# A pre-norm decoder layer on eight cores: queries and keys from two sign arrays, the value scales moved by GpSimd's DMA

## Chip, cores and metric

One Trainium2 chip, eight NeuronCores. Every core runs the same program on two of the sixteen sequences (2 x 64 tokens, so 128 tokens fill the 128 partitions). The metric is the device time in microseconds of the slowest core. Engines: TensorE (PE; PEld is its weight load), VectorE (DVE), ScalarE (ACT), GpSimd (POOL) and SyncE (SP), which issues the loads. The profile shows one execution of the slowest core, here core 3.

## What is computed

```python
x = x + self_attention(layernorm(x))      # causal, 16 heads of 16
x = x + cross_attention(layernorm(x), ctx)  # 16 heads of 128, keys and values from ctx
x = x + ffn(layernorm(x))                 # base layer, a shared and two of six routed low-rank experts

def bitlinear(x, w):                      # qkv and projection of the self attention
    s = 127 / max(|x|) per token;   xq = clip(round(x * s), -128, 127) / s
    t = 1 / mean(|w|);              wq = clip(round(w * t), -1, 1) / t     # -1, 0 or 1, times mean(|w|)
    return xq @ wq.T
```

In the cross attention `q` and `k` are scaled by the inverse root of their mean square per head (with gains `gq`, `gk`), and its output goes through `Wo`. The weight scale of the self attention's `w_qkv` is one mean over all three of its parts, so no query can be made before all three have arrived.

## The kernel before

The program is written by hand, engine by engine: each engine runs its own list in the order of the code, and semaphores hold an instruction until what it needs is there. Nothing reorders the lists. SyncE issues all loads in one queue at the start (L296 to L314).

**Ternary weights.** VectorE makes the two thresholds from the sum of magnitudes (`low_threshold`, `high_threshold`), then for part 0 (queries), 1 (keys) and 2 (values) one operation `below` (L538, 1 where the weight is under the low threshold, into `minus`) and one operation `ternary` (L553, 1 where it is over the high one, less `minus`). Queries and keys go into `wqkT`, which spreads each head's 16 channels over 32 rows with zeros between. TensorE multiplies them by the quantised tokens `xqT` (L970, eight matmuls each for queries and keys) behind eight matmuls that only keep it busy (`warm(WARM_TERNARY)`, L844).

**Token scales.** `a_deq` holds one scale per token, so per partition (L641). Between the query and the key matmuls TensorE turns it into a row (L978, into `a_row`, for the keys) and copies it to both partition halves (L981, eight passes of one column). ScalarE copies that to `a_both` (L453), and with it scales the value tokens into `vbd` (L462). On ScalarE the `vbd` scaling stands ahead of the exponentials of the self attention (L468). GpSimd's list has nothing between the constants of the start and `keys_squared(0)` (L352), which waits for the first keys of the cross attention.

**Banks.** The cross attention passes its tiles through eight banks of PSUM. `RING` lists the fills of three of them in order (`c`: keys by token, `v`: values, `k`: keys by channel, `o`: values times `Wo`, `p`: transposed probabilities); ScalarE reads them all, in that order. `LATE` lists the fills of two others, which VectorE reads. A fill waits until the bank's last content was read.

**Projection.** Around the self attention's projection (L1063) TensorE runs the `values` matmuls (L867) between steps that wait for others: the transposes of the quantised output `oq` (L1057), the projection, the transposes of the next norm's input `xc2` (L1073), then `value_outputs(0)` (L892) while ScalarE copies `xc2T` (L488), then `queries(0)` (L903).

**Cross attention, second half.** `query_squares(1)` (L912) waits for ScalarE's squares of the last queries. ScalarE makes eight exponentials (`cross_numerators`, L431) per half; VectorE divides by their sums (L756, L758), and TensorE transposes the result (L936).

**Feed-forward.** VectorE adds the residual (L784), takes the mean (L787), subtracts it into `xc3` (L789), takes the variance (L790, L792); ScalarE makes the first inverse root (L513, L515) and VectorE refines it in three steps (`newton`, L528 to L532). TensorE transposes `xc3` (L1115), VectorE copies the result at once (L795), and the router's logits follow (L1121, L805).

Of the kernel before, what the change touches and what calls it, by code (L numbers as in the profile page):

```python
# [27 lines left out]
P = 128  # L28
# [15 lines left out]
E = 6  # L44
# [17 lines left out]
def decoder_block(nc, x, ctxT, w_selfT, w_projT, Wk, Wv, Wo, Wq, g2, ffn_w, ffn_low, ffn_bias, out):  # L62
    with ExitStack() as stack:
# [9 lines left out]
        def flat(t):  # L73
# [33 lines left out]
        minus = sb("minus", [P, 4, KT * DIM], BF16)  # L107
        wqkT = sb("wqkT", [P, 2, KT, HEADS, ROWS], BF16)
# [102 lines left out]
        (wsum_r, wsum_half_r, wtot_mm, wtot_r, low_r, high_r, wmean_r, minus_r, wT_r, ptot_mm, wpT_r) = sems(  # L211
            "wsum_r wsum_half_r wtot_mm wtot_r low_r high_r wmean_r minus_r wT_r ptot_mm wpT_r")
# [26 lines left out]
        RING = "c0 c1 c2 c3 v0 v1 v2 v3 o0 k0 k1 k2 k3 o2 o5 p1 o7".split()  # L239
# [17 lines left out]
        LATE = "o1 p0 o3 o4 o6".split()  # L257
# [64 lines left out]
        def _(pool):  # L322
# [3 lines left out]
            pool.memset(wqkT[:, 1], 0.0)  # L326
# [34 lines left out]

            keys_squared(0)
# [17 lines left out]
        def _(act):  # L380
# [72 lines left out]
            act.activation(a_both[:], small[:, 2 * P:2 * P + PAIR], ACT.Copy).then_inc(a_both_r, 1)  # L453
# [4 lines left out]
            act.wait_ge(a_both_r, 1)  # L458
# [22 lines left out]
            read("v0")  # L481
            act.wait_ge(oq_tp, 1)
            act.activation(flat(oqT[:]), at[1][:].bitcast(BF16)[:, 0:KT * P], ACT.Copy).then_inc(oqT_r, 1)
            keys_rms(0)
            read("v1")
            read("v2")
            act.wait_ge(xc2_tp, 1)
            act.activation(flat(xc2T[:]), small[:, 0:KT * P], ACT.Copy).then_inc(xc2T_r, 1)  # L488
            read("v3")
# [21 lines left out]

            act.wait_ge(c_mv_r, 1)
# [12 lines left out]
        def _(dve):  # L525
# [7 lines left out]

            def below(i):

                dve.wait_ge(low_r, i // 3 + 1)
                raw = wp_raw[:] if i == 3 else w_raw[:, i]
                dve.tensor_scalar(minus[:, i], flat(raw), below_at[:, i // 3:i // 3 + 1], None, ALU.is_lt).then_inc(  # L538
                    minus_r, 1)

            def ternary(i):

                dve.wait_ge(high_r, i // 3 + 1)
                dve.wait_ge(minus_r, i + 1)
                if i < 2:
                    dst = wqkT[:, i].rearrange("p k h r -> p (k h) r")[:, :, 0:HD]
                    src = w_raw[:, i].rearrange("p k (h d) -> p (k h) d", d=HD)
                    low = minus[:, i].rearrange("p (k d) -> p k d", d=HD)
                elif i == 2:
                    dst, src, low = flat(wvT[:]), flat(w_raw[:, i]), minus[:, i]  # L550
                else:
                    dst, src, low = flat(wpT[:]), flat(wp_raw[:]), minus[:, i]
                dve.scalar_tensor_tensor(dst, src, above_at[:, i // 3:i // 3 + 1], low, ALU.is_gt,  # L553
                                         ALU.subtract).then_inc(wpT_r if i == 3 else wT_r, 1)
# [29 lines left out]
            def late_read_out(fill):  # L584
                dve.wait_ge(late_full, LATE.index(fill) + 1)
                i = int(fill[1])
                dst = flat(VWo[:, i]) if fill[0] == "o" else flat(PTb[:, 0:HP // 2, :])
                dve.tensor_copy(dst, late_bank(fill)[:]).then_inc(late_read, 1)  # L588

            dve.memset(warm_in[:], 0.0).then_inc(warm_r, 1)  # L590
            dve.memset(wqkT[:, 0], 0.0).then_inc(wzero_r, 1)
# [178 lines left out]
            late_read_out("o1")  # L770
# [4 lines left out]
            cross_shift(1)  # L775
            late_read_out("p0")
            late_read_out("o3")
            cross_probs(1)
            late_read_out("o4")
# [14 lines left out]
            dve.wait_ge(xc3_tp, 1)  # L794
            dve.tensor_copy(flat(xc3T[:]), at[0][:, 0:KT * P]).then_inc(xc3T_r, 1)  # L795
            dve.tensor_scalar(c_nw[:, 2:3], c_mv[:, 1:2], LN_EPS, None, ALU.add).then_inc(c_nw_r, 1)
            dve.wait_ge(c_nw_r, 1)
# [7 lines left out]
            dve.scalar_tensor_tensor(lg[:], at[1][:, 0:E], c_nw[:, 3:4], bias_sb[:, DIM:DIM + E], ALU.mult,  # L805
# [33 lines left out]
        def _(pe):  # L839
# [32 lines left out]
            def keys_by_channel(i):  # L872
                pe.wait_ge(k_scaled, i + 1)
                ring_claim(pe, f"k{i}")
                for q in range(CH):
                    last = pe.transpose(ring_bank(f"k{i}")[:, q * P:(q + 1) * P], k_tok[:, i * CH + q, :], ident[:])  # L876
                last.then_inc(ring_full, 1)

            def value_outputs(hp):

                pe.wait_ge(ld_wo[hp // 2], 16)
                ring_is_read(pe, f"v{hp // 2}")
                fill = f"o{hp}"
# [6 lines left out]
                for b in range(PAIR):  # L890
# [3 lines left out]
                last.then_inc(full, 1)  # L894
# [21 lines left out]
            def cross_scores(t):  # L916
                ring_is_read(pe, f"k{2 * t + 1}")
# [47 lines left out]
            for w, done in ((0, q_mm), (1, k_mm)):  # L965

                pe.wait_ge(wT_r, w + 1)
                for k in range(KT):
                    for blk in range(BLK):
                        last = pe.matmul(at[w][:, blk * P:(blk + 1) * P],  # L970
                                         flat(wqkT[:, w, k, blk * HPB:(blk + 1) * HPB, :]),
                                         xqT[:, k, :], start=k + blk == 0, stop=k == KT - 1,
                                         skip_group_check=True)
                last.then_inc(done, 1)
                if w == 0:
                    pe.wait_ge(a_deq_r, 1)
                    pe.wait_ge(wtot_r, 1)
                    pe.matmul(small[:, P:2 * P], a_deq[:].to_broadcast([P, P]), ident[:], start=True, stop=True)  # L978
                    for b in range(PAIR):
# [3 lines left out]
                    last.then_inc(a_row_mm, 1)  # L983
# [22 lines left out]
            pe.wait_ge(wT_r, 3)  # L1006
# [11 lines left out]
            pe.wait_ge(a_both_r, 1)  # L1018
# [33 lines left out]
            values(1)  # L1052

# [5 lines left out]
            values(2, (0,))  # L1059
# [5 lines left out]
            values(2, (1,))  # L1065
            values(3)

# [7 lines left out]
            value_outputs(0)  # L1075
# [19 lines left out]
            late_is_read(pe, "o3")  # L1095
            ring_is_read(pe, "o2")
# [15 lines left out]
            warm(5)  # L1112
            pe.wait_ge(xc3_r, 1)
            for k in range(KT):
                last = pe.transpose(at[0][:, k * P:(k + 1) * P], xc3[:, k * P:(k + 1) * P], ident[:])  # L1115
            last.then_inc(xc3_tp, 1)
            warm(2)
# [78 lines left out]
```

## Time and profile before

| | us |
|---|---|
| median of 3 runs (lowest to highest) | 63.58 (63.3 to 63.74) |
| the profiled execution, its own time | 63.78 |
| its span, core 3 | 62.0 |
| spans of the eight cores | 61.0 to 62.0 |
| granted clock of TensorE, by core | 0.984 to 1.000 |
| busy in the span: PE, DVE, ACT, POOL | 54.2, 38.2, 30.6, 13.4 |

The span runs from the first to the last instruction of a core, and 1.78 us of the execution's time lie outside it. Times in the timeline are microseconds from the span's start. In a row of the timeline the last bracket is the time in which the engine was idle before it, and who released it. Matmuls are pipelined: a row's length is that of the group plus the drain of its last matmul, so what TensorE is occupied by a group is best read from the start of the next group.

### The profile page before, as it was taken

How to read it: one execution, taken by the hardware profiler on the slowest of the kernel's cores; microseconds unless marked ns; L12 is line 12 of the kernel's file. 1: busy time of each engine (PE TensorE's matmuls, PEld its weight loads, DVE VectorE, ACT ScalarE, POOL GpSimd, SP SyncE). 2: the span in 40 equal slices, each digit the busy share in tenths (PEclk: the TensorE clock that was granted, in tenths of full speed). 3: DMA queues.
4: the chain of work that ended last, by engine and by line, in shares of the span. 5: the costliest groups of instructions: out<-in, count | busy, mean ns of one | idle time of the engine just before them, and what ended most of it. 6: DMA issues, size and time to landing. Idle time of an engine off the chain costs nothing.

```text
span 62.0 us, 1488 instructions; the slowest of 8 cores (61.0 to 62.0 us)
## 1 busy us (share of the span) xinstructions
PE 54.2 (87%) x561; PEld 37.9 (61%) x561; DVE 38.2 (62%) x115; ACT 30.6 (49%) x91; POOL 13.4 (22%) x37
## 2 busy tenths in 40 slices
PE   2999839879989996999999999989999999989520
PEld 0333223648846995877999999759556666439200
DVE  4098049983987999799744446446970912488650
ACT  5343342350698333767273467997499253033200
POOL 6881000000026965029048000000000000000400
PEclk9999999999999999999999999999999999999996
DMA  0566999899999999999500000000000000000002
GB/s 0 152 136 211 302 387 201 229 225 323 392 404 301 333 296 309 296 296 322 184 0 5 0 11 0 0 0 0 0 0 11 0 0 0 0 0 0 0 0 85
DMA packets 3302, 8.38 MB, mean 135 GB/s; under 512 B 496, under 2 KB 1120, under 8 KB 3296
## 3 DMA queue, kind: packets, MB, share of 16 engines
q1 hardware_dynamic: 3296, 8.30, 43.7%
q8 instruction: 4, 0.07, 0.4%
q14 instruction: 2, 0.02, 0.1%
HBM read 8.17 MB, written 0.13 MB: 134 GB/s over the span
## 4 chain that ended last, share of the span: by engine, by line
PE 49%; DVE 23%; DMA 10%; ACT 8%; issue 4%; SPq 2%; DVEq 0%; ACTq 0%
PE bank L892 11%; DMA w_raw<-w_selfT 10%; PE bank L903 9%; PE bank L944 6%; PE bank L912 3%; PE bank L922 3%; PE bank L867 3%; ACT Pb L431 3%; PE bank L876 2%; PE bank L1000 2%; ACT kgT L410 2%; DVE wpT L553 2%; DVE minus L538 2%; PE bank L936 2%; PE bank L1027 1%
## 5 line engine op out<-in xcount | busy, mean ns | idle before, releaser
L844 PE MATMUL bank<-warm_in 128*128 128x512 bf16 x32 | 10.1, 475 | 1.2 <-DVE warm_in L590 1.2
L892 PE MATMUL bank<-Wo_sb,vT 128*64 128x256 f32 x64 | 8.3, 387 | 0.0
L903 PE MATMUL bank<-xc2T,Wq_sb 128*128 128x128 f32 x64 | 7.9, 277 | 0.0
L352 POOL TENSOR_TENSOR k_sq<-k_tok 128x512 f32<-128x512 f32 x4 | 4.7, 1189 | 14.4 <-ACT k_tok L404 14.4
L903 PEld LDWEIGHTS bank<-xc2T,Wq_sb 128*128 128x128 f32 x64 | 7.5, 192 | 0.4 <-issue 0.4
L844 PEld LDWEIGHTS bank<-warm_in 128*128 128x128 bf16 x32 | 3.6, 118 | 6.3 <-issue 3.7
L431 ACT ACTIVATE Pb<-bank,b_shift,q_ss 128x64 f32<-128x64 f32 x16 | 6.2, 404 | 0.2 <-DVE b_shift L750 0.2
L376 POOL TENSOR_TENSOR x2b<-x,bias_sb 128x256 f32<-128x256 f32 x1 | 0.7, 722 | 24.0 <-DVE gate L819 24.0
L892 PEld LDWEIGHTS bank<-Wo_sb,vT 128*64 128x64 f32 x64 | 4.2, 136 | 2.4 <-issue 1.0
L359 POOL TENSOR_TENSOR k_tok<-k_tok,k_ss 128x512 f32<-128x512 f32 x4 | 4.1, 1040 | 5.7 <-DVE k_ss L532 5.7
L726 DVE COPY qT<-bank 128x512 f32<-128x512 f32 x4 | 2.8, 692 | 4.1 <-PE bank L903 4.1
L855 PE MATMUL bank<-Wk_sb,ctxT_sb 128*128 128x256 f32 x16 | 4.5, 398 | 0.0
L412 ACT ACTIVATE VWo<-bank 128x512 f32<-128x512 f32 x4 | 2.4, 598 | 3.8 <-PE bank L892 3.8
L588 DVE COPY VWo<-bank 128x512 f32<-128x512 f32 x4 | 2.8, 690 | 2.3 <-PE bank L892 2.3
L867 PE MATMUL bank<-ctxT_sb,Wv_sb 128*128 128x128 f32 x32 | 4.1, 277 | 0.0
L418 ACT ACTIVATE q_sq<-qT 128x512 f32<-128x512 f32 x4 | 2.5, 627 | 3.2 <-DVE qT L726 3.2
L867 PEld LDWEIGHTS bank<-ctxT_sb,Wv_sb 128*128 128x128 f32 x32 | 3.9, 192 | 0.1
L944 PE MATMUL bank<-VWo,PTb 128*64 128x256 f32 x32 | 3.8, 380 | 0.0
L404 ACT ACTIVATE k_tok<-bank 128x512 f32<-128x512 f32 x4 | 2.4, 591 | 1.9 <-PE bank L855 1.9
L431 ACT ACTIVATION_READ_ACCUMULATOR Pb<-bank,b_shift,q_ss 128x1 f32 x16 | 3.3, 205 | 0.0
L410 ACT ACTIVATE kgT<-bank,g 128x512 f32<-128x512 f32 x4 | 2.7, 679 | 0.9 <-PE bank L876 0.9
L944 PEld LDWEIGHTS bank<-VWo,PTb 128*64 128x64 f32 x32 | 2.2, 137 | 1.2 <-DVE VWo L588 0.2
(180 smaller groups left out, 95.8 us busy)
## 6 DMA issues: line engine op xcount, KB each, us to landing
Wo_sb<-Wo SPq DMA_DIRECT2D x4, 512.0 KB, 14.9
Wq_sb<-Wq SPq DMA_DIRECT2D x4, 512.0 KB, 15.2
Wk_sb<-Wk SPq DMA_DIRECT2D x2, 512.0 KB, 7.2
Wv_sb<-Wv SPq DMA_DIRECT2D x2, 512.0 KB, 11.2
w_raw<-w_selfT SPq DMA_DIRECT2D x3, 256.0 KB, 5.6
ffn_sb<-ffn_w SPq DMA_DIRECT2D x1, 374.0 KB, 17.8
wp_raw<-w_projT SPq DMA_DIRECT2D x1, 256.0 KB, 8.6
bias_sb<-ffn_bias SPq DMA_DIRECT2D x1, 131.0 KB, 16.0
```

Of the source, the lines that this page charges most:

```text
L352: pool.tensor_tensor(k_sq[:, chunk(j), :], k_tok[:, chunk(j), :], k_tok[:, chunk(j), :], ALU.mult).then_inc(k_sq_r, 1)
L359: pool.tensor_tensor(k_tok[:, chunk(j), :], k_tok[:, chunk(j), :], by_head(k_ss[:, 5, chunk(j)], CH, XD), ALU.mult).then_inc(k_scaled, 1)
L410: act.activation(flat(kgT[:, chunk(i), :]), src, ACT.Identity, scale=g[:]).then_inc(ring_read, 1)
L431: last = act.activation(Pb[:, h, :], pair[t][:, (h - t * HP) * SEQ:(h - t * HP + 1) * SEQ], ACT.Exp, bias=b_shift[:, h:h + 1], scale=q_ss[ ...
L588: dve.tensor_copy(dst, late_bank(fill)[:]).then_inc(late_read, 1)
L726: dve.tensor_copy(flat(qT[:, chunk(j), :]), at[j % 2][:]).then_inc(qT_r, 1)
L844: pe.matmul(to[:], warm_in[:, 0:P], warm_in[:], start=True, stop=True)
L855: last = pe.matmul(ring_bank(f"c{i}")[:, to], ctxT_sb[:], Wk_sb[:, i * CH * XD:(i + 1) * CH * XD][:, to], start=True, stop=True)
L867: last = pe.matmul(ring_bank(f"v{i}")[:, q * P:(q + 1) * P], Wv_sb[:, h * XD:(h + 1) * XD], ctxT_sb[:], start=True, stop=True)
L892: last = pe.matmul(dst[halves[q], b * DIM:(b + 1) * DIM], vT[:, 2 * hp + q, halves[b]], Wo_sb[:, 2 * hp + q, :], start=True, stop=True)
L903: last = pe.matmul(at[j % 2][:, q * P:(q + 1) * P], Wq_sb[:, j, k, q * XD:(q + 1) * XD], xc2T[:, k, :], start=k == 0, stop=k == KT - 1)
L944: last = pe.matmul(small[halves[b], 0:DIM], PTb[:, hp, halves[b]], VWo[:, hp, b, :], start=hp == 0, stop=hp == HP - 1)
```

## The change

- **Signs.** `wqkT` becomes `signs`: two arrays each for queries and keys, one of -1 where the weight is under the low threshold and one of +1 where it is over the high one. `signed` makes each by one VectorE operation with the threshold alone. TensorE multiplies both by `xqT` and sums them in PSUM: 16 matmuls for the queries and 16 for the keys. Four arrays are zeroed at the start, three by VectorE and one by GpSimd. Values and projection keep `below` and `ternary`.
- **Value scales.** The copies to both partition halves on TensorE and ScalarE go. GpSimd issues four DMAs of 64 partitions x 4 bytes from `a_deq` to `a_both` when `a_deq` is there; `vbd` waits for all four.
- **Order around the projection.** The first half of `values(2)` moves ahead of the transposes of `oq`, its second half behind them; the first half of `value_outputs(0)` moves ahead of the transposes of `xc2`. ScalarE reads `v1` before the copy of `oqT`, and `v3` before that of `xc2T`.
- **Banks.** `k3` leaves the ring, and VectorE reads it; `o1` and `o3` join the ring, and ScalarE reads them. The exponentials are cut 5 + 3 and 3 + 5, with the read of `o3` inside the second half's eight.
- **Feed-forward.** ScalarE subtracts the mean in place of VectorE; transposes and copies of `xc3` go by halves, each into a bank of its own; two fewer matmuls that only keep TensorE busy (4 and 1 for 5 and 2).

```diff
-        RING = "c0 c1 c2 c3 v0 v1 v2 v3 o0 k0 k1 k2 k3 o2 o5 p1 o7".split()
+        RING = "c0 c1 c2 c3 v0 v1 v2 v3 o0 k0 k1 k2 o1 o3 o5 p1 o7".split()
-        LATE = "o1 p0 o3 o4 o6".split()
+        LATE = "k3 o2 p0 o4 o6".split()
...
+            pool.wait_ge(a_deq_r, 1)
+            for b in range(PAIR):
+                for q in range(2):
+                    pool.dma_start(a_both[halves[q], b:b + 1], a_deq[halves[b], :]).then_inc(a_both_r, 16)
             keys_squared(0)
...
-            act.activation(a_both[:], small[:, 2 * P:2 * P + PAIR], ACT.Copy).then_inc(a_both_r, 1)
             weight_magnitudes(3)
...
-            act.wait_ge(a_both_r, 1)
+            act.wait_ge(a_both_r, 16 * 2 * PAIR)
...
+            act.wait_ge(c_mean_r, 1)
+            act.activation(xc3[:], x2[:], ACT.Identity, bias=c_sum[:, 1:2]).then_inc(xc3_r, 1)
             act.wait_ge(c_mv_r, 1)
...
+            def signed(i, side):
+
+                dve.wait_ge((high_r, low_r)[side], 1)
+                at_, op, one = ((above_at, ALU.is_gt, 1.0), (below_at, ALU.is_lt, -1.0))[side]
+                dve.tensor_scalar(signs[:, i, side].rearrange("p k h r -> p (k h) r")[:, :, 0:HD],
+                                  w_raw[:, i].rearrange("p k (h d) -> p (k h) d", d=HD), at_[:, 0:1], one, op,
+                                  ALU.mult).then_inc(signs_r, 1)
...
-            below(0)
+            dve.wait_ge(wzero_r, 1)
+            signed(0, 1)
             high_threshold(0, wtot[:])
-            dve.wait_ge(wzero_r, 1)
-            ternary(0)
+            signed(0, 0)
...
-            dve.tensor_scalar(c_sum[:, 1:2], c_sum[:, 0:1], 1.0 / DIM, None, ALU.mult).then_inc(c_mean_r, 1)
-            dve.wait_ge(c_mean_r, 1)
-            dve.tensor_scalar(xc3[:], x2[:], c_sum[:, 1:2], None, ALU.subtract).then_inc(xc3_r, 1)
+            dve.tensor_scalar(c_sum[:, 1:2], c_sum[:, 0:1], -1.0 / DIM, None, ALU.mult).then_inc(c_mean_r, 1)
...
+            for k in range(KT):
+                dve.wait_ge(xc3_tp, k + 1)
+                dve.tensor_copy(xc3T[:, k, :], at[k][:, 0:P]).then_inc(xc3T_r, 1)
...
-                pe.wait_ge(wT_r, w + 1)
-                for k in range(KT):
...
+                for n, side in enumerate((1, 0)):
+                    pe.wait_ge(signs_r, 2 * w + n + 1)
...
-                    for b in range(PAIR):
-                        for q in range(2):
-                            last = pe.matmul(small[halves[q], 2 * P + b:2 * P + b + 1], ident[:, halves[b]], a_deq[:],
-                                             start=True, stop=True)
```

On TensorE, from the transposes of the quantised tokens to the mask ahead of the scores, the list before reads:

```order
L959 MATMUL bank<-ident_b,xq 128x128 x2
L844 MATMUL bank<-warm_in 128x512 x8
L970 MATMUL bank<-xqT,wqkT 128x128 x8
L978 MATMUL bank<-ident,a_deq 128x128
L981 MATMUL bank<-a_deq,ident 64x1 x4
L970 MATMUL bank<-xqT,wqkT 128x128 x8
L991 MATMUL bank<-mask,ident_b 128x512 x2
```

The changed list at the same place:

```order
L982 MATMUL bank<-ident_b,xq 128x128 x2
L859 MATMUL bank<-warm_in 128x512 x8
L994 MATMUL bank<-xqT,signs 128x128 x16
L1002 MATMUL bank<-ident,a_deq 128x128
L994 MATMUL bank<-xqT,signs 128x128 x16
L1011 MATMUL bank<-mask,ident_b 128x512 x2
```

Both groups of eight have become sixteen, and the four copies of `a_deq` to the halves are gone.

On TensorE around the projection (L867 is `values`, L1057 the transposes of `oq`, L1063 the projection, L1073 the transposes of `xc2`, L892 `value_outputs`, L903 `queries`), before:

```order
L867 MATMUL bank<-ctxT_sb,Wv_sb 128x128 x8
L1057 MATMUL bank<-ident_b,oq 128x128 x2
L867 MATMUL bank<-ctxT_sb,Wv_sb 128x128 x2
L1063 MATMUL bank<-wpT,oqT 128x256 x2
L867 MATMUL bank<-ctxT_sb,Wv_sb 128x128 x6
L1073 MATMUL bank<-ident,xc 128x128 x2
L892 MATMUL bank<-Wo_sb,vT 64x256 x4
L903 MATMUL bank<-xc2T,Wq_sb 128x128 x8
```

The changed list there:

```order
L882 MATMUL bank<-ctxT_sb,Wv_sb 128x128 x10
L1077 MATMUL bank<-ident_b,oq 128x128 x2
L882 MATMUL bank<-ctxT_sb,Wv_sb 128x128 x2
L1083 MATMUL bank<-wpT,oqT 128x256 x2
L882 MATMUL bank<-ctxT_sb,Wv_sb 128x128 x4
L914 MATMUL bank<-Wo_sb,vT 64x256 x2
L1093 MATMUL bank<-ident,xc 128x128 x2
L914 MATMUL bank<-Wo_sb,vT 64x256 x2
L926 MATMUL bank<-xc2T,Wq_sb 128x128 x8
```

Two `values` matmuls stand ahead of the transposes of `oq`, and only two of the four `value_outputs` matmuls are left between the transposes of `xc2` and the first queries.

On ScalarE, in the second half of the cross attention (L423 and L425 the inverse root of the queries' mean squares, L412 a read of an `o` fill, L431 the exponentials), before:

```order
L423 ACTIVATE q_ss<-q_ss 128x8
L425 ACTIVATE q_ss<-q_ss 128x8
L412 ACTIVATE VWo<-bank 128x512
L431 ACTIVATE Pb,b_tot<-bank,b_shift,q_ss 128x64 x8
L412 ACTIVATE VWo<-bank 128x512
```

The changed list there:

```order
L427 ACTIVATE q_ss<-q_ss 128x8
L429 ACTIVATE q_ss<-q_ss 128x8
L416 ACTIVATE VWo<-bank 128x512
L435 ACTIVATE Pb,b_tot<-bank,b_shift,q_ss 128x64 x3
L416 ACTIVATE VWo<-bank 128x512
L435 ACTIVATE Pb,b_tot<-bank,b_shift,q_ss 128x64 x5
L416 ACTIVATE VWo<-bank 128x512
```

One more read of a bank stands among the eight exponentials.

## Rows read from the trace of the kernel before

**Rows 1.** The chain of waits: start us, us, what; its stretch 13.1 to 17.6

```profile
13.11 0.70 DVE kTa L653
...
16.91 0.73 ACT Sa L468
```

**Rows 2.** Timeline, TensorE and VectorE 9.1 to 12.5: start us, us, engine line, idle before

```profile
9.12 1.89 PE L844 MATMUL bank<-warm_in 128*128 128x512 bf16 x8
9.57 0.49 DVE L538 TENSOR_SCALAR minus<-w_raw,below_at 128x512 bf16<-128x512 f32 x1
...
10.23 0.75 DVE L553 SCALAR_TENSOR_TENSOR wqkT<-w_raw,above_at,minus 128x512 bf16<-128x512 f32 x1
10.89 0.21 DVE L641 SCALAR_TENSOR_TENSOR a_deq<-a_step,wmean 128x1 f32<-128x1 f32 x1
11.12 0.61 PE L970 MATMUL bank<-xqT,wqkT 128*128 128x128 bf16 x8
11.56 0.44 PE L978 MATMUL bank<-ident,a_deq 128*128 128x128 f32 x2
12.45 0.62 PE L970 MATMUL bank<-xqT,wqkT 128*128 128x128 bf16 x8
```

**Rows 3.** Timeline, ScalarE, the scaling of the value tokens

```profile
15.71 0.84 ACT L462 ACTIVATE vbd<-bank,a_both 128x256 f32<-128x256 f32 x2 [2.39 <-PE bank L1012]
```

**Rows 4.** DMA issues by line: KB each, median us to landing

```profile
x_sb<-x SPq DMA_DIRECT2D x1, 128.0 KB, 2.4
...
g_sb<-g SPq DMA_DIRECT2D x1, 1.0 KB, 10.9
```

**Rows 5.** Timeline: four issues in a row on SyncE's queue; one GpSimd operation

```profile
7.86 3.06 SPq L309 DMA_DIRECT2D Wq_sb<-Wq  x4
...
18.20 1.04 POOL L352 TENSOR_TENSOR k_sq<-k_tok 128x512 f32<-128x512 f32 x1 [13.36 <-ACT k_tok L404]
```

**Rows 6.** Timeline, 27.5 to 29.7: a short VectorE operation beside GpSimd

```profile
27.55 2.04 POOL L359 TENSOR_TENSOR k_tok<-k_tok,k_ss 128x512 f32<-128x512 f32 x2 [3.42 <-DVE k_ss L532]
...
28.70 0.92 DVE L575 TENSOR_SCALAR k_ss<-k_ss 128x8 f32<-128x8 f32 x1
```

**Rows 7.** Timeline, TensorE and ScalarE around the projection

```profile
22.22 1.95 PE L867 MATMUL bank<-ctxT_sb,Wv_sb 128*128 128x128 f32 x16
24.67 0.29 PE L1057 MATMUL bank<-ident_b,oq 128*128 128x128 bf16 x2 [0.50 <-DVE oq L699]
...
27.48 1.08 PE L892 MATMUL bank<-Wo_sb,vT 128*64 128x256 f32 x8
27.59 0.38 ACT L488 ACTIVATE xc2T<-bank 128x256 f32<-128x256 f32 x1 [0.60 <-PE bank L1073]
28.49 2.05 PE L903 MATMUL bank<-xc2T,Wq_sb 128*128 128x128 f32 x16
```

**Rows 8.** Timeline, second half of the cross attention

```profile
41.11 1.10 PE L912 MATMUL bank<-ones,q_sq 128*64 128x1 f32 x32 [0.28 <-ACT q_sq L418]
...
44.11 0.60 ACT L412 ACTIVATE VWo<-bank 128x512 f32<-128x512 f32 x1 [1.14 <-PE bank L892]
44.88 0.40 ACT L431 ACTIVATE Pb<-bank,b_shift,q_ss 128x64 f32<-128x64 f32 x1 [0.17 <-DVE b_shift L750]
...
48.12 0.20 DVE L756 RECIPROCAL b_rs<-b_tot 128x8 f32<-128x8 f32 x1 [1.71 <-ACT Pb L431]
```

**Rows 9.** Timeline, the start of the feed-forward layer

```profile
54.17 0.35 DVE L789 TENSOR_SCALAR xc<-x,c_sum 128x256 f32<-128x256 f32 x1
54.43 0.42 DVE L790 BATCH_NORM_STATS2 c_st<-x 128x6 f32<-128x256 f32 x1
...
55.12 0.42 DVE L795 COPY xc3T<-bank 128x256 f32<-128x256 f32 x1
55.43 0.20 ACT L515 ACTIVATE c_r<-c_ln 128x1 f32<-128x1 f32 x1
...
55.74 0.16 DVE L528 SCALAR_TENSOR_TENSOR c_nw<-c_nw,c_r 128x1 f32<-128x1 f32 x1
```

More of the change, by code:

```diff
@@ L481, in _ @@
             read("v0")
+            read("v1")
             act.wait_ge(oq_tp, 1)
@@ L642, in _ @@
                                      ALU.mult).then_inc(a_deq_r, 1)
-            below(1)
             dve.wait_ge(cst_zero, 1)
-            ternary(1)
+            signed(1, 1)
+            signed(1, 0)
             below(2)
@@ L873, in keys_by_channel @@
                 pe.wait_ge(k_scaled, i + 1)
[L874 to L883, printed above, removed]
+                fill = f"k{i}"
                 if fill in RING:
@@ L889, in value_outputs @@
                     dst, full = late_bank(fill), late_full
-                for b in range(PAIR):
+                for q in range(CH):
+                    last = pe.transpose(dst[:, q * P:(q + 1) * P], k_tok[:, i * CH + q, :], ident[:])
+                last.then_inc(full, 1)
+            def value_outputs(hp, parts=(0, 1)):
+                pe.wait_ge(ld_wo[hp // 2], 16)
+                ring_is_read(pe, f"v{hp // 2}")
+                fill = f"o{hp}"
+                if fill in RING:
+                    if 0 in parts:
+                        ring_claim(pe, fill)
+                    dst, full = ring_bank(fill), ring_full
+                else:
+                    late_claim(pe, fill)
+                    dst, full = late_bank(fill), late_full
+                for b in parts:
                     for q in range(2):
@@ L893, in value_outputs @@
                                          Wo_sb[:, 2 * hp + q, :], start=True, stop=True)
-                last.then_inc(full, 1)
+                if 1 in parts:
+                    last.then_inc(full, 1)
             def queries(j):
@@ L965, in _ @@
             for w, done in ((0, q_mm), (1, k_mm)):
-                pe.wait_ge(wT_r, w + 1)
-                for k in range(KT):
[L969 to L973, printed above, removed]
+                for n, side in enumerate((1, 0)):
+                    pe.wait_ge(signs_r, 2 * w + n + 1)
+                    for k in range(KT):
+                        for blk in range(BLK):
+                            last = pe.matmul(at[w][:, blk * P:(blk + 1) * P],
+                                             flat(signs[:, w, side, k, blk * HPB:(blk + 1) * HPB, :]),
+                                             xqT[:, k, :], start=n + k + blk == 0, stop=n == 1 and k == KT - 1,
+                                             skip_group_check=True)
                 last.then_inc(done, 1)
@@ L977, in _ @@
                     pe.wait_ge(wtot_r, 1)
-                    pe.matmul(small[:, P:2 * P], a_deq[:].to_broadcast([P, P]), ident[:], start=True, stop=True)
-                    for b in range(PAIR):
-                        for q in range(2):
-                            last = pe.matmul(small[halves[q], 2 * P + b:2 * P + b + 1], ident[:, halves[b]], a_deq[:],
-                                             start=True, stop=True)
-                    last.then_inc(a_row_mm, 1)
+                    pe.matmul(small[:, P:2 * P], a_deq[:].to_broadcast([P, P]), ident[:], start=True,
+                              stop=True).then_inc(a_row_mm, 1)
             score_banks = (at[0], pair[1])
@@ L1052, in _ @@
             values(1)
+            values(2, (0,))
             pe.wait_ge(oq_r, 1)
@@ L1058, in _ @@
             last.then_inc(oq_tp, 1)
-            values(2, (0,))
+            values(2, (1,))
             pe.wait_ge(oqT_r, 1)
@@ L1064, in _ @@
             last.then_inc(proj_mm, 1)
-            values(2, (1,))
             values(3)
+            value_outputs(0, (0,))
             pe.wait_ge(low_r, 2)
@@ L1074, in _ @@
             last.then_inc(xc2_tp, 1)
-            value_outputs(0)
+            value_outputs(0, (1,))
             pe.wait_ge(x1_r, 1)
```

91 lines of the change are left out of this document (45 added, 46 removed).

## Prediction

> **What bounds the kernel now.** I read the spans of the cores first (61.0 to 62.0 us, clock near 1 on all, so no die holds the others up), then the chain of waits, then the timeline of each place that the change touches. At the start everything hangs on the last of the three self-attention weights; from there the chain is one thread through VectorE, TensorE and ScalarE: thresholds, signs, query and key matmuls, the keys' scaling (kTa) at 13.11, scores, and the first exponential at 16.91 [rows 1]. TensorE is busy for 54.2 of the 62.0 us, and from the projection to the end of the cross attention it is most of the chain, so there a place is worth what idle time it takes out of TensorE's list; the feed-forward layer is a thread again. A change at any of these places counts in full, unless a later wait takes it back.
>
> **The signs.** Before, VectorE needs 0.49 for the low threshold and 0.75 for the high one with the subtraction, per array [rows 2]. The eight query matmuls start at 11.12 and the next group at 11.56: eight occupy 0.44, a group of 0.61 drains for 0.17, and one matmul takes 0.055. The eight matmuls that keep TensorE busy start at 9.12 and last 1.89, so without their drain TensorE is free at 10.84; it waited until 11.12 for the query signs, which end at 10.98 [rows 2].
>
> After: the -1 array of the queries takes the place of L538, 9.57 to 10.06; the +1 array starts at 10.23 as L553 does. Its duration is not in the trace: one source, two operations, output in runs of 16. Bounds are 0.49 (L538) and 0.75 (L553); it ends at 10.72 to 10.98, and the two key arrays, from about 10.8, by 11.7 to 12.5. TensorE can then begin at 10.84: 16 x 0.055 = 0.88 to 11.72, the row of scales 0.38 (11.56 to 11.94, where the removed copies began) to 12.10, 16 key matmuls to 12.98, drained at 13.15. With the long duration the last key array is there at 12.5, and its eight matmuls end at 13.17: the same. Before, the keys ended at 12.45 + 0.62 = 13.07. So TensorE's doubled work eats what VectorE saves: **+0.08**. Bounds: 0.00 (TensorE's list has no gap left from 10.84 on) and +0.36, if the first query matmul still starts at 11.12. I take the row of the matmuls that keep it busy. The three zeroings on VectorE, once one, cost nothing: they lie in its wait for the first load.
>
> **The value scales.** `a_deq` starts 0.66 after L553 does (10.89 against 10.23) [rows 2]; its end was 11.10, and with 0.49 for 0.75 ahead of it 10.84. The limit: vbd takes 0.84 on ScalarE, ahead of the exponential due at 16.91 + 0.08 [rows 1, 3], so vbd must start by 16.15; later than that, every microsecond counts, as ScalarE's exponentials, TensorE's transposes and the copies after them stand behind it. For a DMA of GpSimd there is no row. For the time per issue the nearest are 0.76 (four issues of SyncE in 3.06) and 1.04 (the GpSimd operation) [rows 5]; for the landing 2.4 (the first load, alone) and 10.9 (1 KB behind other loads of its queue) [rows 4]. Short ends: 10.84 + 3 x 0.76 + 2.4 = 15.5, hidden with 0.6 to spare; with 1.04 it is 16.4, late by 0.2. With 10.9 it would be 24.9, late by 8.7; that row stood behind weights of its own queue, and GpSimd's has none ahead, so I take the short landing: **0.0**, with 0.2 inside the error. It cannot be below zero, because vbd also waits for the value matmuls as before. GpSimd's own list loses nothing: it waits for `c0` until 18.2 [rows 5].
>
> **Projection.** The 16 passes of `values` start at 22.22 and occupy TensorE to 24.00 (1.95 less the drain), 0.11 each; the transposes of `oq` come at 24.67 [rows 7]. Four passes (0.45) now fill that gap. The same room behind goes to the first half of `value_outputs(0)`. What is left between the transposes of `xc2` and the first queries is half of 1.08 less drain: 27.48 + 0.46 = 27.94; the copy of `xc2T` ends at 27.97 [rows 7], and the queries can start at about 28.03 for 28.49: 0.46 earlier.
>
> **Cross attention.** At 41.11 TensorE also lost 0.28 to ScalarE's squares [rows 8]. ScalarE's read of `k3` ahead of them goes to VectorE, one exponential (0.40) comes in its place; I put that point 0.7 earlier in all. But the eight exponentials of the second half, from 44.88 to the reciprocal at 48.12, are 3.24, and the read of `o3`, 0.60 like the read at 44.11, now lies among them [rows 8]: 44.88 - 0.70 + 3.24 + 0.60 = 48.02 for 48.12. TensorE's last transposes wait for that, and behind them its list is as before. Of 0.7 there remain **-0.10**; bounds -0.7 (nothing given back) and 0.
>
> **Feed-forward.** Without L789 the variance starts at 54.17 for 54.43, and L515 ends at 55.37 for 55.63. ScalarE's subtraction takes about 0.4 for 0.35 (256 columns took it 0.38 in the copy of `xc2T` [rows 7]). A half copy I put at 0.29, 0.42 less 128 columns at 1 ns each; two of them, from about 54.95 (the subtraction ends at 54.6, one half's transpose behind it, an estimate), end at 55.5, and the refinement starts at 55.45 for 55.74 [rows 9]: **-0.30**, bounds -0.1 and -0.4. The dropped matmuls that kept TensorE busy lay in waits.
>
> **Sum.** 0.08 + 0.00 - 0.10 - 0.30 = -0.32: 63.78 - 0.32 = 63.46 in the profiled execution's terms. The median of the runs was 0.20 lower, which gives 63.26; I forecast **63.4 us**, 63.1 to 63.7 for this case alone.
>
> **Rivals.**
> *The transfers come late (slower).* Rows show the two engines shutting each other out: an operation of 8 elements on VectorE took 0.92, from 28.70 to 29.62, beside a pair of GpSimd operations that ends at 29.59 [rows 6]. Turned around: from about 10.8 on VectorE runs both key arrays and the low threshold of the values back to back, to 12.1. If GpSimd cannot prepare its first transfer before that, the last lands at 12.1 + 3 x 0.76 + 2.4 = 16.8 or, with 1.04, at 17.6: late by 0.6 to 1.5, so 64.0 to 64.9. It decides from a landing after 16.15. Against it: VectorE has waits from 12.1 to 13.1, and the issue may need less. The weights still being loaded would add to it.
> The Trainium skill, SBUF — State Buffer, section "SBUF: two separate sides", states this rule: GpSimd writes the descriptors of its DMAs through a port pair that VectorE holds during its faster one-source modes, and cannot write them meanwhile. The row of 0.92 agrees with the lock, seen from the other side; that it holds a DMA back, no run shown here tells. By that rule this case is the rival just priced.
>
> *The signs cost more (no change).* If TensorE starts the queries at 11.12 all the same, the front loses 0.36 for 0.08: 63.7. For it: the matmuls' ends are modelled. Against it: the signs are there 0.8 earlier.
>
> *The middle keeps its gain (faster).* If ScalarE takes the read of `o3` without moving its last exponential, the 0.7 stays: 63.4 - 0.6 = 62.8. For it: the first queries behind the projection are ready sooner than TensorE takes them. Against it: VectorE idled 1.71 for these exponentials already [rows 8].
>
> **How the numbers follow.** About 1% (0.64) is what a measurement here can tell from no change. Forecast case 0.41; dearer signs 0.12; late transfers 0.33, of which 0.27 is beyond 64.2; the kept gain 0.14. Faster by over 1% (under 62.9): 0.14 and 0.03 of the forecast's lower edge, 0.17. Slower (over 64.2): 0.27. Within: 0.56. The range 62.7 to 65.0 leaves out half of the fast rival's lower side and the late transfers beyond 1.6.
>
> **What would show it.** In the changed profile: keys' scaling starting at 13.1 to 13.2 after the last weight as here; vbd released by the value matmuls, not by a DMA; the first queries 0.4 to 0.5 earlier behind `oq`; VectorE's second reciprocal within 0.2 of its old place; the refinement 0.3 earlier behind x2. Wrong if the wait ahead of vbd names the transfers and the first exponential is late by as much, if the query matmuls start at their old place, or if the second half's exponentials end well before or after 48.

## The result and the profile after

The changed kernel takes 69.32 us (69.19 to 69.64) beside 63.44 us for the kernel before on the same chip: ratio 1.094, interval 1.089 to 1.100. The forecast was 63.4 us and the range ended at 65.0. Ratios compare executions in which no die ran longer at a lower clock. The profiled execution after took 69.64 us; its slowest core is 6, with a span of 67.8 us.

Stages, from start to start in the timelines (before on core 3, after on core 6), show where the 6 us lie (x2 is the residual sum ahead of the feed-forward layer, y the output):

| stage | before | after | difference |
|---|---|---|---|
| weights' sum (8.13 / 7.87) to keys' scaling (kTa) | 4.98 | 4.98 | 0.00 |
| weights' sum to first exponential (Sa) | 8.78 | 13.36 | +4.58 |
| exponential to transposes of `oq` | 7.76 | 9.93 | +2.17 |
| transposes of `oq` to first queries | 3.82 | 3.50 | -0.32 |
| transposes of `oq` to x2 | 28.84 | 28.38 | -0.46 |
| x2 to y | 5.87 | 5.71 | -0.16 |

The first row is part of the second, and the fourth of the fifth. The other four sum to 6.13; y starts 5.87 later, as the weights' sum came 0.26 earlier on core 6.

The first loss is the transfers. The chain of waits of the kernel after, which answers to [rows 1] (start, duration, what), has a piece that was not there: after the last value matmul it names no engine for 5.07 us, until vbd.

```profile
12.85 0.70 DVE kTa L669
...
15.07 0.36 PE bank L1032 x8
15.44 5.07 issue
20.88 0.47 ACT vbd L465
21.34 0.62 ACT Sa L471
22.01 1.12 PE bank L1046 x4
```

The timeline of the front after answers to [rows 2, 3]. The sign arrays take 0.48 each, the query matmuls start at 10.59, 2.72 after the weights' sum, and GpSimd starts its transfers at 10.90, beside VectorE's operations.

```profile
10.38 0.21 DVE L657 SCALAR_TENSOR_TENSOR a_deq<-a_step,wmean 128x1 f32<-128x1 f32 x1
10.51 0.48 DVE L543 TENSOR_SCALAR signs<-w_raw,below_at 128x512 bf16<-128x512 f32 x1
10.59 1.06 PE L994 MATMUL bank<-xqT,signs 128*128 128x128 bf16 x16
10.90 0.48 DVE L543 TENSOR_SCALAR signs<-w_raw,above_at 128x512 bf16<-128x512 f32 x1
10.90 1.23 POOL L365 DMA_DIRECT2D a_both<-a_deq  x2 [5.91 <-DVE a_deq L657]
...
20.50 0.84 ACT L465 ACTIVATE vbd<-bank,a_both 128x256 f32<-128x256 f32 x2 [6.83 <-issue]
```

The view of the tile `a_both` on core 6 prices a transfer: issue (least, median, most, ns), first and last issue, and the time to landing. The last was issued at 12.6, no later than forecast (13.1); they landed after 6.8 to 7.8 us instead of 2.4. The bracket at vbd says "issue" because no engine's instruction releases it, only a semaphore of the transfers: the last issue and the longest landing give 12.6 + 7.8 = 20.4, and vbd starts at 20.50.

```profile
L365 POOL DMA_DIRECT2D a_both<-a_deq x4: 518/521/712, 10.9 to 12.6; - x4
...
DMA to landing us min/median/max: 6.8/6.8/7.8
```

The second loss stands in the stretches after the wait (columns: stretch, length, busy time of PE, PEld, DVE, ACT and POOL with counts, granted clock, DMA share, GB/s). TensorE was busy for 1.73 of 5.60 us, then its granted clock was 0.50 of full speed, 1.2 of 2.4 GHz, for 6 us. In the kernel before all these stretches read 1.00; its row for the second of them stands last.

```profile
15.40:21.00 5.60, 1.73 (x10) 1.23 (x8) 2.67 (x8) 0.50 (x2) 0.00 (x0) 0.97 0.96 312
21.00:24.00 3.00, 1.99 (x8) 1.71 (x9) 0.00 (x0) 2.76 (x6) 1.20 (x2) 0.50 1.03 355
24.00:27.00 3.00, 3.00 (x18) 2.17 (x19) 2.45 (x5) 1.02 (x2) 1.04 (x1) 0.50 0.99 343
27.00:30.00 3.00, 3.00 (x42) 2.85 (x39) 2.21 (x7) 0.77 (x2) 1.24 (x2) 0.92 0.76 273
```

```profile
21.00:24.00 3.00, 3.00 (x32) 2.83 (x28) 2.83 (x8) 1.19 (x2) 2.50 (x3) 1.00 0.95 307
```

In the same stage VectorE operations fall beside GpSimd's. After, on core 6, `oq` takes 1.01 and ends 0.15 behind GpSimd's, for 0.29 before, and the transposes start 0.75 later than they would have. On cores 0, 2 and 4 the operation ahead of it, `o_up`, is the long one (0.97 to 1.14, for 0.35 on the others).

```profile
29.80 1.12 POOL L352 TENSOR_TENSOR k_sq<-k_tok 128x512 f32<-128x512 f32 x1 [1.51 <-ACT k_tok L408]
...
30.06 1.01 DVE L715 TENSOR_SCALAR oq<-o_up 128x256 bf16<-128x256 f32 x1
```

But the kernel before has such an overlap in this stage too: there `wpT` takes 1.34, for 0.75 after. So the 2.17 does not split cleanly into a part of the clock and a part of the overlaps. Before:

```profile
19.95 2.64 POOL L352 TENSOR_TENSOR k_sq<-k_tok 128x512 f32<-128x512 f32 x2 [0.56 <-ACT k_tok L404]
...
20.36 1.34 DVE L553 SCALAR_TENSOR_TENSOR wpT<-wp_raw,above_at,minus 128x512 bf16<-128x512 f32 x1
```

The cross attention after answers to [rows 8]. The second half's exponentials start at 50.52, which is 19.36 after the transposes of `oq` for 20.21 before; the read of `o3` puts 0.48 between two of them; the reciprocal comes 3.73 after the first for 3.24.

```profile
50.52 0.41 ACT L435 ACTIVATE Pb<-bank,b_shift,q_ss 128x64 f32<-128x64 f32 x1 [1.18 <-DVE b_shift L766]
...
51.68 0.60 ACT L416 ACTIVATE VWo<-bank 128x512 f32<-128x512 f32 x1
52.16 0.42 ACT L435 ACTIVATE Pb<-bank,b_shift,q_ss 128x64 f32<-128x64 f32 x1
...
54.25 0.20 DVE L772 RECIPROCAL b_rs<-b_tot 128x8 f32<-128x8 f32 x1 [1.10 <-ACT Pb L435]
```

The feed-forward layer after answers to [rows 9]. Behind x2 (59.54) the variance comes 0.38 earlier than before. But ScalarE's subtraction takes 0.51, the half copies end at 61.61, and the refinement starts 1.99 after x2 for 2.23; then the logits wait another 0.22 for their matmuls.

```profile
59.54 0.42 DVE L800 SCALAR_TENSOR_TENSOR x<-bank,x 128x256 f32<-128x256 f32 x1 [1.90 <-PE bank L967]
...
60.19 0.51 ACT L516 ACTIVATE xc<-x,c_sum 128x256 f32<-128x256 f32 x1 [1.78 <-DVE c_sum L803]
...
61.12 0.49 DVE L811 COPY xc3T<-bank 128x128 f32<-128x128 f32 x2 [0.22 <-PE bank L1135]
61.53 0.15 DVE L533 SCALAR_TENSOR_TENSOR c_nw<-c_nw,c_r 128x1 f32<-128x1 f32 x1
...
62.29 0.23 DVE L820 SCALAR_TENSOR_TENSOR lg<-bank,c_nw,bias_sb 128x6 f32<-128x6 f32 x1 [0.22 <-PE bank L1141]
```

### The profile page after: what moved, and what is told of

Its sections match the earlier page's. It is cut to its first block, busy times and chain, and to the rows that moved or that the text cites. A ratio compares the mean times of both kernels' runs of the same rounds, so it can differ in the third digit from the quotient of the medians.

```text
span 67.8 us, 1506 instructions; the slowest of 8 cores (64.9 to 67.8 us)
## 1 busy us (share of the span) xinstructions
PE 56.7 (84%) x566; PEld 40.8 (60%) x567; DVE 38.6 (57%) x117; ACT 31.0 (46%) x91; POOL 15.4 (23%) x41
## 4 chain that ended last, share of the span: by engine, by line
PE 57%; DVE 11%; issue 10%; DMA 8%; ACT 8%; SPq 2%; DVEq 0%
PE bank L926 11%; DMA w_raw<-w_selfT 8%; PE bank L914 6%; PE bank L882 5%; PE bank L870 5%; ACT Pb L435 5%; PE bank L935 3%; PE bank L1046 3%; PE bank L897 3%; PE bank L994 3%; PE bank L967 3%; PE bank L859 3%; PE bank L1066 2%; PE bank L1020 2%; DVE Pb L774 2%
## 5 line engine op out<-in xcount | busy, mean ns | idle before, releaser
L352 POOL TENSOR_TENSOR k_sq<-k_tok 128x512 f32<-128x512 f32 x4 | 4.2, 1062 | 13.4 <-ACT k_tok L408 13.4
L1046 PE MATMUL bank<-ident,Sa 128*128 128x128 f32 x8 | 2.2, 428 | 4.9 <-ACT Sa L471 4.9
L870 PE MATMUL bank<-Wk_sb,ctxT_sb 128*128 128x256 f32 x16 | 5.9, 493 | 0.0
L1046 PEld LDWEIGHTS bank<-ident,Sa 128*128 128x128 f32 x8 | 1.6, 224 | 5.6 <-ACT Sa L471 5.3
L694 DVE COPY PTa<-bank 128x256 f32<-128x256 f32 x2 | 0.8, 425 | 6.3 <-PE bank L1046 6.3
L416 ACT ACTIVATE VWo<-bank 128x512 f32<-128x512 f32 x5 | 3.0, 594 | 2.5 <-PE bank L914 2.5
L465 ACT ACTIVATE vbd<-bank,a_both 128x256 f32<-128x256 f32 x2 | 0.8, 470 | 6.8 <-issue 6.8
```

The costliest lines, as they stand in the source:

```text
L352: pool.tensor_tensor(k_sq[:, chunk(j), :], k_tok[:, chunk(j), :], k_tok[:, chunk(j), :], ALU.mult).then_inc(k_sq_r, 1)
L416: act.activation(flat(VWo[:, i]), src, ACT.Copy).then_inc(ring_read, 1)
L870: last = pe.matmul(ring_bank(f"c{i}")[:, to], ctxT_sb[:], Wk_sb[:, i * CH * XD:(i + 1) * CH * XD][:, to], start=True, stop=True)
L1046: last = pe.transpose(col, flat(Sa[:, 2 * hp:2 * hp + 2, :]), ident[:])
```

## The experiments

Two theories of the landing: the pieces of 4 bytes meet the weights' loads on the DMA engines (contention), or a transfer of GpSimd is this slow on a free chip too (slow route). Of the lock in the prediction's rival the changed profile shows no trace: the first issue starts beside VectorE's operations. Times of "before" were taken on the same chip beside each run.

**Probe.** To the kernel before:

```diff
+ pool.wait_ge(a_deq_r, 1)
+ for b in range(PAIR):
+     for q in range(2):
+         pool.dma_start(probe[halves[q], b:b + 1], a_deq[halves[b], :]).then_inc(probe_r, 16)
...
+ pool.wait_ge(b_shift_r, 2)
...
+         pool.dma_start(probe[halves[q], 2 + b:3 + b], a_deq[halves[b], :]).then_inc(probe_r, 16)
```

> The kernel before, with four added GpSimd transfers of the same 4-byte pieces into an unused tile at the time of a_deq, which nothing computes with, and the same four again at about 45 us, when no weights are being loaded. Contention theory (the landing is long because the pieces share the DMA engines with the weights' loads): the early ones land in 5 to 8 us, the late ones in 2 to 3 us. Slow-route theory (a transfer of GpSimd in 64 pieces takes this long on a free chip too): early and late both 5 to 8 us. Either way the time is that of the kernel before within 0.4 us, since GpSimd has idle time at both places.

63.75 us beside 63.44: ratio 1.003, interval 0.997 to 1.009. The view of the tile on core 6, stretch 9 to 22 and then stretch 40 to 50:

```profile
L367 POOL DMA_DIRECT2D probe<-a_deq x4: 518/522/670, 10.3 to 12.0; - x4
...
DMA to landing us min/median/max: 6.1/6.3/8.4
```

```profile
L382 POOL DMA_DIRECT2D probe<-a_deq x4: 518/524/572, 44.0 to 45.6; - x4
...
DMA to landing us min/median/max: 1.7/1.9/2.3
```

The same instructions in the same program: 6.3 us beside the loads (DMA share 0.96 from 9 to 20), 1.9 without (0.01 from 40 to 50). Over the eight cores it is 5.4 to 8.4 and 1.7 to 2.7. That is contention.

**Loads held back.** To the changed kernel, on SyncE ahead of the value projection's weights:

```diff
+ sp.wait_ge(a_both_r, 16 * 2 * PAIR)
```

> The changed kernel, with SyncE's queue holding every load that it issues from the value projection's weights on until the four transfers have landed. Contention theory: fewer bytes in flight, so the transfers land sooner, in 2.4 to 4 us, vbd starts by 16 to 17, and the first exponential is late by 1 us at most. Slow-route theory: landing stays at 5 to 8 us and vbd at 20 to 20.5. The time itself also bears what the held loads cost later and decides nothing.

64.81 us beside 63.44 (ratio 1.015, interval 1.006 to 1.025). Landing fell to 1.6 (core 3; 1.5 to 2.2 over all cores), with a DMA share of 0.03 in the stretch 12 to 13, and vbd starts at 15.7, its old place after the weights' sum. The wait is gone; the kernel still loses as the query weights are now late (TensorE waits 1.54 for them at 29.78).

```profile
12.00:13.00 1.00, 1.00 (x19) 0.99 (x17) 0.13 (x2) 1.00 (x3) 1.00 (x3) 1.00 0.03 0
```

```profile
L366 POOL DMA_DIRECT2D a_both<-a_deq x4: 522/523/714, 11.1 to 12.9; - x4
L466 ACT ACTIVATE vbd<-bank,a_both x2: 467/470/474, 15.7 to 16.1; 128x256 f32<-128x256 f32 x2
...
DMA to landing us min/median/max: 1.6/1.6/1.8
```

**ScalarE's queue.** In the changed kernel:

```diff
- pool.dma_start(a_both[halves[q], b:b + 1], a_deq[halves[b], :]).then_inc(a_both_r, 16)
+ act.dma_start(a_both[halves[q], b:b + 1], a_deq[halves[b], :]).then_inc(a_both_r, 16)
```

> The changed kernel, with the four transfers issued on ScalarE's queue instead of GpSimd's. Contention theory: the landing stays 5 us or more, vbd at 19 to 20.5, the time within 1.5 us of the changed kernel's. Slow-route theory: landing about 2.4 us, as for the first load, vbd at 15.5 to 16.5, the time 63 to 64.5 us (four issues at 0.3 to 0.8 on ScalarE delay the copies behind them).

69.95 us (ratio 1.101, interval 1.094 to 1.107); landing 6.3 to 8.4 on core 6, 5.7 to 8.7 over all cores. The time itself says less, as ScalarE's issues also put the keys' scaling 1.1 to 1.6 later. Another issuer meets the same wait, so neither GpSimd's route nor a lock on it is the cause.

**The transfers alone.** The kernel before, with `a_both` filled by the four transfers and its copies on TensorE and ScalarE taken out.

> The kernel before with one edit: a_both filled by the four GpSimd transfers, no copies on TensorE and ScalarE. Theory that the transfers alone make the loss: the time is the changed kernel's plus the 0.6 us that its other edits gained here (69.3 + 0.6), 69 to 70.5. Rival (the doubled sign matmuls or the moved reads take part in the loss): 66 to 68.5.

70.04 us (ratio 1.098, interval 1.089 to 1.107), as the theory of this run has it. From the weights' sum to the first exponential it takes 13.75 on core 3, to the transposes of `oq` 9.02 more, and then every stage is that of before to 0.01. One edit makes the whole loss.

**Two transfers.** In the changed kernel, each half's own scales copied by ScalarE:

```diff
- for q in range(2):
-     pool.dma_start(a_both[halves[q], b:b + 1], a_deq[halves[b], :]).then_inc(a_both_r, 16)
+ pool.dma_start(a_both[halves[1 - b], b:b + 1], a_deq[halves[b], :]).then_inc(a_both_r, 16)
...
+ act.activation(a_both[halves[b], b:b + 1], a_deq[halves[b], :], ACT.Copy).then_inc(a_own_r, 1)
```

> The changed kernel with two transfers instead of four: each half's own scales are copied by ScalarE, and GpSimd issues only the two that cross the halves. Theory that a small transfer waits its turn behind the weights whatever their number: landing still 5 to 7 us, the last issue 1.1 us earlier, vbd 0.5 to 1.5 us earlier, the time 67.5 to 69 us. Rival (the number of pieces sets the landing, each piece waiting behind a load's piece): landing halves to 2.5 to 4 us, vbd at 16 to 17.5, the time 64 to 66 us.

68.06 us beside 63.68, with a spread (66.75 to 68.82) that leaves the size of the gain open. The landing decides: 5.4 to 7.2 us over the eight cores, vbd 17.3 to 18.5. Half the pieces, much the same landing (5.4 to 7.8 with four); vbd starts 10.0 to 11.0 after the weights' sum for 10.8 to 12.6, 1.4 earlier in the median, of which the two issues saved are 1.04.

**vbd behind the exponentials.** In the changed kernel, ScalarE's scaling of the values (its waits with it) moved behind its copy of `PTa` (the transposed probabilities):

```diff
+ act.activation(flat(PTa[:, 0:HP // 2, :]), at[1][:], ACT.Copy).then_inc(PTa_r, 1)
+ act.wait_ge(v_mm, 1)
+ act.wait_ge(a_both_r, 16 * 2 * PAIR)
...
+ last = act.activation(vbd[:, b, :, :, 0:HD], src, ACT.Copy, scale=a_both[:, b:b + 1])
```

> The changed kernel with the scaling of the values (vbd) moved behind the exponentials and the copy of the probabilities on ScalarE, so that the exponentials no longer stand behind the transfers. The transfers land at 18 to 20.5 as before; theory that the loss is the place of the wait, not the transfers as such: the first exponential at its old place (8.8 us after the weights' sum), the attention's output late by 1 to 2.5 us, no fall of the granted clock, 64 to 65.5 us. Rival (everything waits for vbd all the same): 67 us or more.

63.58 us beside 63.68: ratio 0.999, interval 0.996 to 1.003. Better than expected (64 to 65.5). The transfers still land 5.4 to 7.6 us after issue, but six of eight cores lose at most 0.15 between the exponential and the transposes of `oq`, and the clock stays at 0.99 to 1.00. Cores 5 and 7 lose 1.0 and 0.8: there vbd starts 3.6 and 3.4 after the exponential, for 2.4 to 2.8 on the others, so the late landing still counts. `oq` again takes 1.01 beside GpSimd on them, but it does so on cores 1 and 2 as well, which lose only 0.15 and 0.10. Core 7:

```profile
19.61 0.84 ACT L479 ACTIVATE vbd<-bank,a_both 128x256 f32<-128x256 f32 x2 [0.91 <-issue]
...
23.41 1.12 POOL L352 TENSOR_TENSOR k_sq<-k_tok 128x512 f32<-128x512 f32 x1 [0.35 <-ACT k_tok L408]
...
23.66 1.01 DVE L715 TENSOR_SCALAR oq<-o_up 128x256 bf16<-128x256 f32 x1
```

**TensorE kept busy in the wait.** In the changed kernel:

```diff
+ warm(20, ring[2])
  pe.wait_ge(Ea_r, 1)
```

> The changed kernel with 20 matmuls on unused data put into TensorE's list ahead of the transposes of the exponentials, so that TensorE has work while the transfers are late. Theory that 2.2 us of the loss is the lowered clock after TensorE's wait: the first exponential is as late as in the changed kernel (4 to 5 us after its old place), but the granted clock stays at 1.0 behind it and the stage from the exponential to the transposes of the attention's output takes 7.8 to 8.6 instead of 9.9, so 67.5 to 68.5 us. Rival (the stage is long for another reason, GpSimd's lock on VectorE or the loads): 69 to 70 us with the clock at 1.0.

68.43 us beside 63.58 (ratio 1.073, interval 1.068 to 1.079; the changed kernel 1.094). In the profiled execution core 3 stands out (span 69.2, the others 64.0 to 65.7): its last landing took 9.6, TensorE still waited 2.34 for the exponential behind the added matmuls, and its clock fell to 0.50 as well. So the comparison is of core 0 with core 0. After, the wait left TensorE without work from 18 to 21 and the clock at 0.50 from 21 to 24; with the added matmuls it stays at 1.00, and the stage to the transposes of `oq` takes 7.76, exactly as before, for 9.08. First the kernel after, then the experiment:

```profile
18.00:21.00 3.00, 0.00 (x0) 0.00 (x1) 0.00 (x0) 1.50 (x4) 0.00 (x0) 0.95 0.97 335
21.00:24.00 3.00, 3.00 (x11) 2.67 (x12) 0.56 (x2) 2.35 (x5) 1.51 (x3) 0.50 0.99 330
```

```profile
18.00:21.00 3.00, 3.00 (x18) 1.63 (x17) 0.00 (x0) 2.15 (x5) 0.13 (x1) 1.00 1.00 335
21.00:24.00 3.00, 3.00 (x45) 2.40 (x43) 2.07 (x4) 2.15 (x5) 2.43 (x4) 1.00 1.02 326
```

On cores 0, 1, 2 and 4 the stage is 7.75 to 7.76, for 9.08 to 9.77 in the kernel after. On 5, 6 and 7 it is 8.65 to 9.27 with the clock at 1.00: there the added matmuls outlast the wait (the transposes of the exponentials start 1.09 to 1.80 after the exponential, for 0.77 on core 1), and VectorE's `minus` falls beside GpSimd (1.16 to 1.32 for 0.48). So the stage can be 0.9 longer with the clock at 1.00.

**Scales back on TensorE.** Three kernels tell what the rest of the change is worth. The first is the changed kernel with the four copies of before between the query and key matmuls; the second has them behind the key matmuls:

```diff
- pool.dma_start(a_both[halves[q], b:b + 1], a_deq[halves[b], :]).then_inc(a_both_r, 16)
+ for b in range(PAIR):
+     for q in range(2):
+         last = pe.matmul(ring[2][halves[q], b:b + 1], ident[:, halves[b]], a_deq[:], start=True, stop=True)
+ last.then_inc(a_row_mm, 1)
...
+ act.activation(a_both[:], ring[2][:, 0:PAIR], ACT.Copy).then_inc(a_both_r, 1)
```

The third is the first with the ternary weights of queries and keys as before, without sign arrays.

> The changed kernel with the scales spread as before (four copies on TensorE between the query and the key matmuls, one copy on ScalarE), everything else of the change kept. Theory that the transfers alone made the loss and the rest of the change gains 0.6 us by its stages (projection and cross attention 0.46, feed-forward 0.16, signs 0.0): the copies come back between the two groups of matmuls at some 0.40, so 63.44 - 0.62 + 0.40 = 63.2, 62.8 to 63.4. Rival (the rest is worth nothing by itself, and the gains in the changed profile were only slack that the late transfers made): 63.4 to 63.9.

> As the run with the copies back on TensorE, but with them behind the key matmuls, where TensorE waits for the keys' scaling: 62.7 to 63.0, that is 0.2 to 0.4 below that run. Rival (the copies were hidden anyway): the same time as that run within 0.15.

> As the run with the copies back on TensorE, but with the ternary weights of queries and keys made as before (low threshold, then high threshold with the subtraction, 8 matmuls each); only the moved reads, the filled TensorE gaps and the feed-forward edits of the change are kept. By the prediction's term the signs cost 0.08, so it is within 0.15 of that run with signs; what stage by stage the changed profile shows (keys' scaling 4.98 after the weights' sum, as before, but without the copies between) makes the signs cost about 0.35 when the copies are back, so 62.8 for 63.2. Rival (the signs are the gain): slower than that run by 0.2 or more.

| kernel | us | ratio to before, interval | weights' sum to kTa |
|---|---|---|---|
| copies at the old place | 63.39 | 0.996 (0.994 to 0.999) | 5.41 |
| copies behind the keys | 62.95 | 0.988 (0.984 to 0.992) | 4.98 |
| old place, no signs | 62.75 | 0.985 (0.982 to 0.989) | 4.98 |

In all three the stages from the exponential on are 7.75 to 7.76, 28.38 to 28.40 and 5.71 to 5.72, so some -0.6 against before. The first kernel's time lies at the edge between its theory (62.8 to 63.4) and the rival (63.4 to 63.9); these stages decide for the theory. What differs is the front. With doubled matmuls the copies lie in TensorE's full list and cost 0.43 (the third is faster than the first by 0.64; its expectation had 0.4); behind the keys they cost nothing, as the second shows. The times of the second and third can't be told apart. The timeline of the first:

```profile
10.64 1.06 PE L991 MATMUL bank<-xqT,signs 128*128 128x128 bf16 x16
...
11.91 0.40 PE L1002 MATMUL bank<-a_deq,ident 128*64 128x1 f32 x8
...
12.24 1.07 PE L991 MATMUL bank<-xqT,signs 128*128 128x128 bf16 x16
...
13.34 0.69 DVE L666 TENSOR_TENSOR kTa<-bank,a_row 128x512 f32<-128x512 f32 x1 [1.45 <-PE bank L991]
```

**Signs early.** The prediction held that TensorE's list, with eight matmuls on unused data ahead of the queries, hides what the sign arrays save. So, to the kernel with the copies behind the keys:

```diff
- warm(WARM_TERNARY, pair[0])
+ warm(5, pair[0])
```

> The run with the scales' copies behind the key matmuls, and with 5 instead of 8 of the matmuls on unused data ahead of the query matmuls. Theory that the sign arrays are ready earlier and only that list of TensorE hid it: the query matmuls start 0.5 to 0.65 us earlier, the keys' scaling 4.4 to 4.6 us after the weights' sum instead of 4.98, the time 62.2 to 62.6 us, 0.4 to 0.5 below that run. Rival (the sign arrays themselves or the query tokens set the start, or the clock falls with fewer such matmuls): keys' scaling at 4.85 to 5.0 or later, the time within 0.15 of that run or above it.

62.35 us beside 63.68: ratio 0.980, interval 0.977 to 0.984. The keys' scaling comes 4.46 to 4.48 after the weights' sum, 0.51 earlier, with the clock at 0.99 to 1.00. Core 2: five matmuls, and now the list (to 9.74, less the drain of 0.17) and the first sign array (to 9.68) end together just ahead of the queries' weight load.

```profile
7.68 0.52 DVE L641 TENSOR_REDUCE wsum<-w_raw 128x1 f32<-128x352 f32 x1 [1.49 <-DMA w_raw<-w_selfT]
...
8.67 1.24 PE L857 MATMUL bank<-warm_in 128*128 128x512 bf16 x5
...
9.19 0.49 DVE L541 TENSOR_SCALAR signs<-w_raw,below_at 128x512 bf16<-128x512 f32 x1
...
9.79 0.97 PEld L992 LDWEIGHTS bank<-xqT,signs 128*128 128x128 bf16 x16 [0.38 <-issue]
...
12.14 0.69 DVE L667 TENSOR_TENSOR kTa<-bank,a_row 128x512 f32<-128x512 f32 x1 [0.50 <-PE bank L992]
```

This version beats both kernels, the one before by 2%.

## Why the prediction was wrong

**The value scales** are the step that failed: "that row stood behind weights of its own queue, and GpSimd's has none ahead, so I take the short landing: 0.0". The short landing is true of nearly idle DMA engines (1.5 to 2.7 in the held loads and the late probe). But at the issue their share was 0.98 (core 6, 8 to 11 us) and 1.06 (11 to 13). Beside that load the landing is 5.2 to 8.7 us (9.6 once), whichever queue issues and whether two or four go out. The page of the kernel before showed the load (a DMA share of 0.8 and more from 6 to 29 us), and the far end (10.9, late by 8.7) was the nearer bound. The term was 0.00; it measured +4.58 in the wait.

The Trainium skill, DMA: Bandwidth & Descriptors, section "Queues, rings and completion order", says that queues have rings on the same sixteen engines, which take turns among them, and that a transfer's completion mark on an engine lands only behind every earlier write of that engine, whatever its queue. That the landing follows the load and not the issuer or the number agrees (1.9 for 6.3 us); no run here shows whether the bytes or only the marks were late.

**What follows a late transfer** was not in any term or rival: TensorE's clock falls to 0.50 behind the idle wait, and other VectorE operations than before fall beside GpSimd's, +2.17 on the slowest core. The busy-wait run shows that with TensorE kept busy the stage is that of before (9.08 to 7.76 on core 0). How much of the 2.17 is the clock itself and how much the shifted overlaps stays open, as no run takes GpSimd's operations away.

**The rival of late transfers** named the right place and the right limit, but priced it at 0.6 to 1.5. Its last sentence, that the weights still being loaded would add to it, named the cause and gave it no price. The cause that it did price fell: GpSimd's first issue started at 10.90 beside VectorE's operations (0.71, the others 0.52), and ScalarE's issues landed no sooner. By the lock rule that the prediction cites (the Trainium skill, SBUF — State Buffer, "SBUF: two separate sides") the issue should have been held back; no run shows that here, and none shows when the descriptors were written.

**The signs**: +0.08 was forecast, 0.00 measured. The queries start 2.72 after the weights' sum (2.71 forecast) and the sign arrays take 0.48 (0.49 was the lower bound). That TensorE's list sets this time is shown too: copies between the groups cost 0.43, and three matmuls fewer ahead give 0.51.

**Projection**: the first queries are 0.32 earlier (0.30 to 0.33 over the cores), not 0.46; 0.10 of the missing 0.14 is the copy of `xc2T`, which starts 3.02 after the transposes of `oq` for 2.92.

**Cross attention**: the term (-0.10 net) was mis-sized at both ends: the exponentials start 0.85 earlier (0.70 forecast) and the read of `o3` adds 0.49 (0.60). So the reciprocal is 0.36 earlier and x2 0.46. The rival that the middle keeps its gain of 0.7 was nearer.

**Feed-forward**: -0.30 forecast, -0.16 measured. The variance did come early; the subtraction took 0.51 for the 0.4 assumed, the half copies ended 2.07 behind x2 instead of 1.99, so the refinement gained 0.24, and then the matmuls of the logits ended last and took 0.08 back.

Without the transfers the stages sum to some -0.6, and a kernel so made is faster by 1.2%. The prediction's own sum gave 63.26; it forecast 63.4 without a reason for the difference.

## What to carry to other kernels

A transfer of a few bytes costs what the DMA engines are doing at that moment: read the DMA share at its issue, not only what stands ahead on its own queue, or put what waits for it behind other work that lasts as long as the landing under that load. A wait of some microseconds on the path can cost more than itself, when TensorE's clock falls behind it and the engines shift against each other. And where filler matmuls (on unused data, to keep TensorE busy) stand ahead of real ones, they decide whether earlier operands are worth anything; their count has to follow the change.

## What was not expected of the hardware

- Pieces of 4 bytes landed in 1.5 to 2.7 us on nearly idle DMA engines and in 5.2 to 8.7 us (9.6 once) beside the weights' loads, from GpSimd's queue and from ScalarE's alike, four or two of them.
- The granted clock did not fall on every core that waited: with two transfers, cores 1, 5 and 6 kept 0.99 to 1.00 over their span and took 7.76 in the stage behind the wait; the other five, at 0.97 and with waits of like length, took 8.96 to 9.05 (on four of them `oq` was also held up by GpSimd). What decides this stays open.
- A VectorE operation of 0.29 us took 1.01 beside a GpSimd operation on five cores of the kernel after; on the other three its neighbour took 0.97 to 1.14 for 0.35, and before it was a third one (1.34 for 0.75), by how the work happened to fall.
